# An attention round of a graph network: the weighing moves to VectorE, the scan's factors come as floats, transfers cover several chunks

**Profiler page.** How to read it: one execution, slowest core, us unless ns; L and a number is a source line. 1 busy time by engine, 2 the same in 40 slices (tenths; PEclk the granted TensorE clock), 3 DMA queues, 4 the chain that set the end, 5 groups by cost and what they waited for, 6 DMA issues and landing times.

```text
span 7627.1 us, 123336 instructions
## 1 busy us (share of the span) xinstructions
PE 3934.0 (52%) x23891; PEld 2569.2 (34%) x23891; DVE 2504.3 (33%) x4351; ACT 2015.7 (26%) x6399; POOL 5551.7 (73%) x5874
## 2 busy tenths in 40 slices
PE   2444444555555545463333346666566666566665
PEld 2233324444444444432222223333333333333332
DVE  5444445555535555533333321111111111111112
ACT  1111124545434545431111111111211111111111
POOL 6777767777757777737777767777677777677776
PEclk9999997666656666665555555565555656556555
DMA  5666657777757777742322244455445555445554
GB/s 141 152 148 151 149 119 158 163 168 163 168 117 160 167 162 168 164 112 59 59 59 59 58 94 111 111 112 111 103 108 112 112 112 111 98 111 111 111 111 91
DMA packets 2188612, 925.91 MB, mean 121 GB/s; under 512 B 1608292, under 2 KB 2071724, under 8 KB 2182124
## 3 DMA queue, kind: packets, MB, share of 16 engines
q1 hardware_dynamic: 1080012, 458.65, 25.0%
q10 hardware_dynamic: 921120, 272.38, 15.6%
q0 software_dynamic: 187392, 193.93, 14.4%
HBM read 657.48 MB, written 266.58 MB: 121 GB/s over the span
## 4 chain that ended last, share of the span: by engine, by line
PE 24%; issue 20%; POOL 10%; DMA 4%; DVE 1%; ACT 1%; POOLq 0%; ACTq 0%; DVEq 0%; SPq 0%
POOL edges_a L1088 9%; PE ps L1400 7%; PE ps L1325 6%; PE ps L1321 6%; DMA edges_a<-src_table,idx 3%; PE ps L1408 3%; PE ps L1311 1%; POOL agg L1116 1%; POOL edges_a L1095 1%; PE ps L772 0%; DVE edges_a L1582 0%; PE ps L1392 0%; DMA dst_table<-split 0%; DVE st L1564 0%; POOLq L1109 0%
## 5 line engine op out<-in xcount | busy, mean ns | idle before, releaser
L1088 POOL DMA_INDIRECT edges_a<-src_table,idx x4040 | 3825.0, 947 | 1392.1 <-issue 1167.5
L1095 POOL DMA_INDIRECT edges_a<-src_table,idx x1616 | 1526.6, 945 | 541.2 <-issue 450.0
L1564 DVE TENSOR_TENSOR_SCAN st<-pen,st,ps 128x512 f32<-128x512 f32 x300 | 384.0, 1280 | 2591.4 <-PE ps L1400 2591.4
L1321 PE MATMUL ps<-ident,edges_a 128*128 128x128 f32 x1212 | 563.6, 465 | 1177.0 <-issue 1024.8
L1311 PE MATMUL ps<-ident,edges_a 128*64 128x128 f32 x1616 | 419.1, 415 | 1252.1 <-DVE edges_a L1582 673.0
L1408 PEld LDWEIGHTS ps<-ident,st 64*128 64x128 f32 (+2 forms) x4444 | 703.5, 206 | 502.3 <-issue 492.3
L1408 PE MATMUL ps<-ident,st 64*128 64x64 f32 (+2 forms) x4444 | 849.4, 338 | 6.0 <-DVE st L1564 6.0
L1564 DVE TENSOR_TENSOR_SCAN st<-edges_a,st,ps 64x512 f32<-64x512 fp8e4 x402 | 511.1, 1271 | 873.3 <-issue 476.5
L1229 ACT ACTIVATE edges_a<-ps,b 128x512 f32<-128x512 f32 x303 | 208.4, 688 | 1913.8 <-PE ps L1325 1913.8
L1321 PEld LDWEIGHTS ps<-ident,edges_a 128*128 128x128 f32 x1212 | 219.6, 181 | 1433.5 <-issue 1266.7
L1311 PEld LDWEIGHTS ps<-ident,edges_a 128*64 128x64 f32 x1616 | 216.7, 158 | 1334.3 <-issue 1258.2
(11 more groups left out here) (202 smaller groups left out, 3354.2 us busy)
## 6 DMA issues: line engine op xcount, KB each, us to landing
states_sum<-hb ACTq DMA_DIRECT2D x1010, 128.0 KB
win_sb<-dst_table SPq DMA_DIRECT2D x1616, 72.8 KB
edges_a<-src_table,idx POOLq DMA_INDIRECT x5656
states_att<-hb ACTq DMA_DIRECT2D x404, 194.0 KB
win_sb<-dst_table ACTq DMA_DIRECT2D x1212, 48.0 KB
win_sb<-dst_table SPq DMA_DIRECT2D x1212, 48.0 KB
dst_b<-in_dst_row SPq DMA_DIRECT2D x50, 1024.0 KB
sel<-onehots SPq DMA_DIRECT2D x303, 128.0 KB
```

Of the source, the lines that this page charges most:

```text
L1088: pool.indirect_dma_start(rows[:, s, j * D:(j + 1) * D], None, srcs[q.r], bass.IndirectOffsetOnAxis(ap=idx[:, s, j:j + 1], axis=0))\
L1095: pool.indirect_dma_start(xe_a[:, s, j * KA:j * KA + D], None, srcs[q.r], bass.IndirectOffsetOnAxis(ap=idx_a[:, s, j:j + 1], axis=0))\
L1321: nc.tensor.matmul(bank(TURNED, s)[:, at_j], rows[:, s, j * P:(j + 1) * P], ident[:, :], is_transpose=True, start=True, stop=False)
L1564: nc.vector.tensor_tensor_scan(st[0:w, s % V, :], d0, d1, init, op0, op1).then_inc(q.st_ready.sem, 1)
```

**Starting point.**

| what | before |
|---|---|
| median of 3 runs | 7627.21 us (7626.16 to 7628.74) |
| the profiled execution: its own time | 7628.89 us |
| the profiled execution: span | 7627.1 us |
| GpSimd busy | 5551.7 us (73%) |
| TensorE matmul busy | 3934.0 us (52%) |
| VectorE busy | 2504.3 us (33%) |
| ScalarE busy | 2015.7 us (26%) |
| first sum round's gathers begin | 64.13 us |
| last gather of the first attention round | 2152.55 us |
| from 2500 to 3150 us: VectorE's scans, products, sums | 165.5, 72.9, 72.4 us |

**Reference program.**

```python
q = x @ wq + bq
k = x @ wk + bk
v = x @ wv + bv
e = edge_attr @ we
ke = k[src] + e
score = jnp.sum(q[dst] * ke, axis=-1) / jnp.sqrt(...)
smax = jax.ops.segment_max(score, dst, num_segments=n_nodes)
a = jnp.exp(score - smax[dst])
denom = jax.ops.segment_sum(a, dst, num_segments=n_nodes)
alpha = a / denom[dst]
msg = alpha[:, None] * (v[src] + e)
out = jax.ops.segment_sum(msg, dst, num_segments=n_nodes)
out = out + x @ ws + bs
```

**Modification.** VectorE weighs a chunk in one product, with the weights read from PSUM; the factors are written once as floats to a table in HBM and fetched as floats; ScalarE writes only each tile's first factor into them. One-hot rows and indices are fetched and copied once for four chunks, edge rows and stored states for two. The last group's weights are made two chunks later.

```diff
@@ -164,6 +166,8 @@
         edge_in = win_sb[0:DE, 0:U * EC].rearrange("p (u e) -> p u e", u=U)
         edge_out = win_sb[:, U * EC:U * EC + U * TC * DE].rearrange("p (u e) -> p u e", u=U)
         dst_b = sb("dst_b", [P, 2 * U, EC], i32)
+        decay = dst_b[0:KA, :, :].bitcast(f32).rearrange("p (g u) e -> p g u e", g=NS)
+        sel_a = sel[:, :, :].rearrange("p u e -> p (u e)")[:, 0:UA * EC].rearrange("p (u e) -> p u e", u=UA)
         tile_same = sb("tile_same", [P, TB, P], f8)
         near = edges_a[0:D, U * EC:U * EC + U * EC // 2].bitcast(f8)\
             .rearrange("p (u e) -> p u e", u=2 * U)
...
@@ -188,13 +190,14 @@
         run_ref = sb("run_ref", [1, GT])
         run_diff = sb("run_diff", [1, GT])
         kept_row = sb("kept_row", [1, GT])
-        kept_part = sb("kept_part", [KA, NS, GT])
         ones_row = sb("ones_row", [1, P])
         tile_last = sb("tile_last", [P, TB])
         last_row = sb("last_row", [1, T])
         tile_pens = rel_rows[:, :, :].rearrange("p v f -> p (v f)")[:, 0:TB * PF].rearrange("p (b f) -> p b f", b=TB)
         st = sb("st", [P, V, EC])
         hb = sb("hb", [P, U, EC])
+        hb_a = hb[:, :, :].rearrange("p u e -> p (u e)")[:, 0:U * TC * KA].rearrange("p (u f) -> p u f", u=U)
+        tile_carry = hb[:, 2:4, :].rearrange("p u e -> p (u e)")[:, 0:TB * P].rearrange("p (b e) -> p b e", b=TB)
         def bank(n, s):
...
@@ -941,6 +946,11 @@
                          tile_same[:, 0:whole, :].bitcast(u8)).then_inc(flags_stored, 16)
             sp.dma_start(tile_flags[whole * P:T, :], tile_same[0:T - whole * P, whole, :].bitcast(u8))\
                 .then_inc(flags_stored, 16)
+            sp.wait_ge(carries_made, 2)
+            tile_rows = carries.rearrange("c (j e) -> (c j) e", e=P)
+            sp.dma_start(tile_rows[0:whole * P, :].rearrange("(b p) e -> p b e", p=P), tile_carry[:, 0:whole, :])\
+                .then_inc(carries_stored, 16)
+            sp.dma_start(tile_rows[whole * P:T, :], tile_carry[0:T - whole * P, whole, :]).then_inc(carries_stored, 16)
             sp.wait_ge(dve_pre, PRE_SCALED)
             sp.dma_start(srcs[0].rearrange("(b p) f -> p b f", p=P), zn[:, :, :]).then_inc(rounds[0].src_stored[0], 16)
             sp.wait_ge(pens_made, 8)
...
@@ -981,31 +991,31 @@
                     if s % GC:
                         return
                     gs_, m = s // GC, min(GC, C - c) if isinstance(c, int) else GC
-                    of = slice(c, c + m) if isinstance(c, int) else bass.ds(c, m)
-                    wait(sp, (q.decay_ready, 2 * (c - GC)))
-                    sp.dma_start(sel[:, 0:m, (1 + gs_) * EC:(2 + gs_) * EC].bitcast(u8),
-                                 flags[of, :].rearrange("(o u) e -> o u e", o=1).to_broadcast([P, m, EC]))\
+                    wait(sp, (q.st_ready, c - GC))
+                    sp.dma_start(decay[:, gs_, 0:m, :].rearrange("p u e -> p (u e)"),
+                                 carries[of_chunks(c, m), :].rearrange("(o u) e -> o (u e)", o=1).to_broadcast([KA, m * EC]))\
                         .then_inc(q.near_ready[gs_].sem, 16)
                 def fetch_att(c, s, n):
                     v = s % U
                     if s % GC == 0:
                         gs_, m = s // GC, min(GC, C - c) if isinstance(c, int) else GC
-                        tiles_of = slice(c * TC, (c + m) * TC) if isinstance(c, int) else bass.ds(c * TC, m * TC)
                         wait(sp, (q.ref_ready, n * NS + gs_ - NS + 1))
-                        sp.dma_start(pens_sb[0:m * TC, gs_, :], pens[tiles_of, :]).then_inc(q.pens_ready[gs_].sem, 16)
+                        sp.dma_start(pens_sb[0:m * TC, gs_, :], pens[of_chunks(c, m, TC), :]).then_inc(q.pens_ready[gs_].sem, 16)
                     wait(sp, (q.query_ready, c - U + 1))
-                    sp.dma_start(sel[:, v, 0:EC].bitcast(u8), onehots[one(c)].rearrange("a p e -> (a p) e"))\
-                        .then_inc(q.in_ready[v].sem, 16)
+                    if s % GC == 0:
+                        sp.dma_start(sel_a[:, s:s + m, :].bitcast(u8), onehots[of_chunks(c, m)].rearrange("u p e -> p u e"))\
+                            .then_inc(q.sel_ready[gs_].sem, 16)
                     _, begins = nc.values_load_multi_w_load_instructions(
                         first_i[0:1, cols(c, TC)], engines=[mybir.EngineType.SP],
                         skip_runtime_bounds_check_because="setup puts every edge's node in [0, N] and pads with N")
                     for j in range(TC):
                         sp.dma_start(win_att(v, j), dsts[r][bass.ds(begins[j], P), :]).then_inc(q.in_ready[v].sem, 16)
-                    wait(sp, (q.weighted, c - UA + 1))
-                    sp.dma_start(xe_a[:, s, :].rearrange("p (j f) -> p j f", f=KA)[:, :, D:D + DE],
-                                 edge_rows[cols(c, EC), :].rearrange("(j p) f -> p j f", p=P))\
-                        .then_inc(q.edge_ready[s].sem, 16)
+                    if s % 2 == 0:
+                        wait(sp, (q.weighted, c - UA + 2))
+                        sp.dma_start(xe_a[:, s:s + 2, :].rearrange("p u (j f) -> p (u j) f", f=KA)[:, :, D:D + DE],
+                                     edge_rows[of_chunks(c, 2, EC), :].rearrange("(k p) f -> p k f", p=P))\
+                            .then_inc(q.edge_ready[s // 2].sem, 16)
                 def fetch_pair(c, s, n):
                     wait(sp, (q.pen_ready, c - U + 1), (q.turned, c - U + 1))
...
@@ -1090,7 +1101,7 @@
                             .then_inc(q.rows_ready[s].sem, 16)
                 def gather_att(c, s, n):
-                    wait(pool, *sources_stored(q), (q.idx_ready, c + 1), (q.weighted, c - UA + 1))
+                    wait(pool, *sources_stored(q), (q.idx_ready, n * NS + s // GC + 1), (q.weighted, c - UA + 1))
                     for j in range(TC):
                         pool.indirect_dma_start(xe_a[:, s, j * KA:j * KA + D], None, srcs[q.r],
                                                 bass.IndirectOffsetOnAxis(ap=idx_a[:, s, j:j + 1], axis=0))\
...
@@ -1158,12 +1169,12 @@
                 def states_out(c, s, n):
                     v, m = s % U, (n * (UA // U) + s // U if k == ATT else n)
-                    wait(act, (q.back, c + 1), (q.st_stored[v], 16 * q.per_step * m))
+                    wait(act, (q.back, c + 1), (q.st_stored[v | 1 if k == ATT else v], 16 * q.per_step * m))
                     if k == MAX:
                         nc.scalar.activation(hb[:, s, :], bank(BACK, s), ACT.Copy).then_inc(q.hb_ready.sem, 1)
                         return
-                    nc.scalar.activation(hb[:, v, 0:TC * kw], bank(BACK, s)[:, 0:TC * kw], ACT.Copy)\
-                        .then_inc(q.hb_ready.sem, 1)
+                    nc.scalar.activation(hb_a[:, v, :] if k == ATT else hb[:, v, 0:TC * kw], bank(BACK, s)[:, 0:TC * kw],
+                                         ACT.Copy).then_inc(q.hb_ready.sem, 1)
                 def edges_back(c, s, n):
...
@@ -1172,11 +1183,12 @@
                 def indices_att(c, s, n):
-                    wait(act, (q.rows_ready[s], 16 * TC * n))
-                    nc.scalar.activation(idx_a[:, s, :], src_i[:, cols(c, TC)], ACT.Copy).then_inc(q.idx_ready.sem, 1)
                     if s % GC == 0:
                         gs_, tiles_n = s // GC, min(GT, T - c * TC) if isinstance(c, int) else GT
                         tiles_of = slice(c * TC, c * TC + tiles_n) if isinstance(c, int) else bass.ds(c * TC, GT)
+                        wait(act, (q.scored, c - GC))
+                        nc.scalar.activation(idx[:, :, :].rearrange("p u k -> p (u k)")[:, s * TC:s * TC + tiles_n],
+                                             src_i[:, tiles_of], ACT.Copy).then_inc(q.idx_ready.sem, 1)
                         wait(act, (q.run_ready, 4 * (n * NS + gs_ - NS + 1)))
                         nc.scalar.activation(row_pens[:, gs_, :, 0:tiles_n], row_pen[:, :, tiles_of], ACT.Copy)\
                             .then_inc(q.row_pens_ready.sem, 1)
...
@@ -1189,8 +1201,9 @@
                     wait(act, (q.run_ready, 4 * (g + 1)), (q.kept_spread, g))
                     nc.scalar.activation(kept_row[:, 0:m], run_diff[:, 0:m], ACT.Exp, scale=float(D) ** -0.5)\
                         .then_inc(q.kept_ready.sem, 1)
-                    wait(act, (q.kept_spread, g + 1))
-                    nc.scalar.activation(kept_part[:, gs_, 0:m], kept_ps[:, 0:m], ACT.Copy).then_inc(q.kept_out.sem, 1)
+                    wait(act, (q.kept_spread, g + 1), (q.near_ready[gs_], 16 * (n + 1)))
+                    starts = decay[:, gs_, :, :].rearrange("p u (j e) -> p (u j) e", e=P)[:, 0:m, 0:1]
+                    nc.scalar.activation(starts, kept_ps[:, 0:m].unsqueeze(2), ACT.Copy).then_inc(q.kept_out.sem, 1)
                 def weights(c, s, n):
...
@@ -1200,28 +1213,6 @@
                     wait(act, (q.diff_ready, g + 1))
```

(111 more changed lines are left out.)

**Forecast.** The prediction took GpSimd's gathers to bound the attention rounds at 5.0 us per chunk of four, and added only the first table's later store and the transfer ahead of it: 7627.2 + 8.3 + 1.5 = 7637 us, within 7620 to 7685 us.

**Effect.** New time over old: 1.3764, so slower.

| | before | after |
|---|---|---|
| median of 8 runs each | 7626.49 us (7623.07 to 7630.01) | 10496.82 us (10487.53 to 10508.77) |
| ratio | | 1.3764 (95% interval 1.3749 to 1.3779) |
| span of the profiled execution | 7627.1 us | 10492.8 us |
| first gather of the sum round | 64.13 us | 73.06 us |
| first gather of the attention rounds | 1140.7 us | 1148.0 us |

The change makes the kernel 2870 us slower. Of that 2818 us lie in the two attention rounds, whose gathers take 4928.9 us from the first to the last instead of 2110.8 us. The rounds begin 7.3 us later, and from their last gather to the first of the next round it takes 169.3 us instead of 127.8 us.

The account below looks back on a forecast made before the run.

Parts of the forecast that it names:

- The gathers set the pace: Attention rounds: GpSimd's gathers, 1.252 us each, make a chunk of four take 5.0 us whatever the other engines do.
- The factors as floats: Attention rounds, fetch of factors: 97 x 8 KB for four chunks instead of 128 x 2 KB; rounds stay within a few us.
- VectorE with the weighing: Attention rounds, VectorE: one more product of 561 ns makes about 3.0 us, 3.4 with small operations, fitting in 5.0 us.
- this order as its risk: Attention rounds, VectorE: weighing after the fifth following chunk's product may free gather buffers 0.5 us late per group, 50 us.
- The later start: Start of first round: table store waits 8.3 us for the factors' copy, then 1.5 us for 413 KB ahead of it.
- Small waits that the change could win: Attention rounds, gathers: rest over 1.245 us, some 5 us each round; part of the faster case, 7606 us, faster 0.08.

**Why the prediction was wrong.**

The prediction was 7637 us, within 7620 to 7685 us; measured were 10497 us. Point by point:

- **The gathers set the pace: "a chunk of four takes 5.0 us whatever the other engines do".** This failed. It holds only while gathered rows are used and freed in time. After the change the gathers waited 2870.8 us for VectorE's weighing, and the two rounds' gathers took 2818 us longer.
- **The factors as floats, "97 x 8 KB for four chunks instead of 128 x 2 KB", stay within a few us.** This is the step that cost most: the prediction named the bytes, put their cost at nothing without a reason, and did not look at the number of rows. A fetch of 97 rows ran as one train of packets, one after the other, as on one DMA engine: 97 times 0.33 to 0.36 us, 33 us in a group that should take 20 us. Once in a group TensorE waited 23 us for the windows of the next chunks, issued behind it on the same queue, and with it VectorE and the gathers stood still. With the factors fetched into 112 rows, more bytes, the packets of a group began within 3.8 us and the kernel took 8171 us: 2326 of the 2870 us are this, the main cause. And the kernel before, with nothing changed but its flags fetched into 97 rows instead of 128, took 8247 us. The Trainium skill, "DMA: Bandwidth & Descriptors", section "Why a DMA increments its semaphore by 16 and not by 1", states the rule: the engines used are the largest number up to 16 that divides the slowest dimension of both sides, here the rows, thus 1 for 97, 16 for 112 or 128. These runs agree: with 97 rows one packet was under way at a time, with 112 rows most often 16.
- **VectorE with the weighing "comes to about 3.0 us in 5.0 us ... so it still fits".** The terms were right (the weighing is 0.53 us), the conclusion was not. Busy time was added up, and the order was not followed: the weighing stood last in VectorE's step, TensorE turns the weighted rows before it makes the next query, and the next product needs that query. VectorE 2.9 us and TensorE 2.9 us take turns, 5.8 us a chunk, where the gathers need 5.0 us. Before, ScalarE did the weighing and ran beside VectorE's step. With the weighing moved ahead of the product, in the kernel with 112 rows, 435 us went (8171 to 7736 us). The prediction did name this order as its risk, but for a chunk weighed too late to free its buffer, and at 50 us; that TensorE's next query also stands behind the weighing was not in it. TensorE's clock is a part of the size: its 2.9 us are those of the lower clock, and at the higher one the loop would take some 4.6 us, an estimate (the rows are in the last section), less than the gathers need.
- **The bytes of the factors were put at nothing too.** 918 KB a group instead of 262 KB were worth 103 us more, when neither the single engine nor the loop was in the way: with the weighing ahead and only 32 rows fetched, as many bytes as the flags had before, and the other 65 set to 1.0 once, which leaves their factors out, 7632 us instead of 7736 us. The gathered rows landed late, VectorE's waits for them in 700 us going from 34 to 128 us.
- **The later start, 8.3 + 1.5 us.** The wait was right: the first table's store waits for the copy of the factors and began 8.3 us later (67.04 instead of 58.70 us). The transfers ahead of it cost 0.6 us and not 1.5 us: the first gather came at 73.06 instead of 64.13 us, 8.9 us later. The attention rounds began 7.3 us later. It is 0.3% of what happened.
- **Small waits that the change could win.** They exist: in the kernel with 32 rows a gather comes every 1.248 instead of 1.252 us. Each of the two rounds takes 1008 instead of 1012 us from its first gather to its last, which hides a part of the late start (7632 us against 7628 us for the kernel before in the same runs).

So the 2870 us are, undone in this order: 2326 us one DMA engine for the factors, 435 us VectorE and TensorE in turns, 103 us the bytes of the factors, and some 6 us the rest. The terms are not independent: with 97 rows left, moving the weighing alone saved only 282 us (10215 us, one run).

**What to carry to other kernels.**

For every transfer whose shape a change touches, look at the row count and not only at the bytes: round it up to a multiple of 16 even where the added rows are never read. When work moves to an engine with room, do not add busy times; walk once around the loop (who produces, who consumes, in which place of each engine's fixed order) and put the new operation where the next engine can start while this one still has other work. A pace that an engine seems to set by itself holds only as long as its buffers come free.

**What the runs showed of the hardware.**

- Unexpected was how far one slow transfer reaches. The total rate fell to 79 GB/s with the engines 0.34 busy, since everything behind it on the queue waits for the one train of packets: eight windows took 27.81 us to issue. A DMA share of 0.34 was the sign of a transfer limit here, not of its absence.
- A fetch of 97 rows in packets of 512 bytes, 199 KB a group, cost the kernel before 620 us; in packets of 8,192 bytes, 795 KB a group, it cost the changed kernel 2326 us.
- TensorE's clock has two levels, 1.2 GHz (0.50) and 2.4 GHz (1.00). For the attention rounds of the changed kernel, with 97 rows and with 112, the view prints a granted clock of 1.00. That reading is wrong: their traces hold no record of the clock before about 6172 and 3860 us, and the view prints 1.00 where there is none. The matmuls tell the level. These are the query's, in the kernel that weighs ahead where its records say 1.00 (1992.5 to 1999 us), in the same kernel where they say 0.50 (1999.5 to 2019 us), and in the changed kernel (2000 to 3000 us):

```profile
L1347 PE MATMUL ps<-win_sb,sel 128*128 128x97 bf16 x24 | 1.4, 207 | 0.0
L1347 PE MATMUL ps<-win_sb,sel 128*128 128x97 bf16 x48 | 4.7, 283 | 0.0
L1346 PE MATMUL ps<-win_sb,sel 128*128 128x97 bf16 x972 | 95.1, 283 | 488.4 <-issue 488.4
```

- With 283 ns the changed kernel ran at the lower level, and so did the one with 112 rows, whose mean is 283 ns as well. In both TensorE stood idle for 3 us in every chunk. In the kernel that weighs ahead the level rose after TensorE had gone from one chunk's work into the next without a gap, and the mean of the stretch is 0.64. Turning, states and query of one chunk at 1.00:

```profile
1994.73 0.65 PE L1402 MATMUL ps<-ident,weighted 128*97 128x128 f32 x4 [1.12 <-DVE weighted L1684]
1995.22 0.50 PE L1418 MATMUL ps<-ident,st 97*128 97x97 f32 x4
1995.56 0.71 PE L1347 MATMUL ps<-win_sb,sel 128*128 128x97 bf16 x12
```

- That is 1.54 us from the first start to the last end, where the same three took 2.77 us in the changed kernel (2037.83 to 2040.60 us). At the higher level its loop of 5.82 us would take some 4.6 us (5.82 - 2.77 + 1.54), an estimate that no run shows: the order and the low clock make the 5.8 us together.
